# A fused four-layer block on one core: head 0's high parts loaded in two pieces, first maxima taken key chunk by key chunk

## The diff under test

In the projection block SyncE waits, after it has issued the stores of chunk 6, for those of the first seven chunks to land, and then loads head 0's high parts for the first 3584 tokens (EARLY) in ten DMAs. The stores of the last chunk come behind. In `attend` three more DMAs bring the last 512 tokens. The first round's 128 maxima are taken with the key chunk as the outer order; the 16 of the last key chunk come at the end and wait for those three DMAs. `q_high` and `k_high` are allocated in the enclosing scope, so that they exist in both blocks. Later heads are loaded whole, as before.

```diff
@@ -48,6 +48,7 @@
 INVERSE_AT = 27
 SLOTS = MAXES + 1
 MRING = 3
+EARLY = T - CH
 PRING = 8
 STATS = 5
 FINISH = 3
@@ -1255,12 +1256,33 @@
             bout = sb("bout", [P, D], stack=s7)
             V = sb("V", [P, KT, D], stack=s7)
             parts = nc.dram_tensor("qk_parts", (2, SPLITS, D, T), bf16, kind="Internal").ap()
-            project(wout, bout, V, parts)
+            q_high = sb("q_high", [P, 2, HALF], bf16, stack=s7)
+            k_high = sb("k_high", [P, 2, T], bf16, stack=s7)
+
+            def head_rows(which, part, h, tokens):
+                return parts[which, part, ds(h * HD, HD), tokens]
+
+            def both_rows(which, h, tokens):
+                return parts[which, 0:2, ds(h * HD, HD), tokens].rearrange("s d c -> d s c")
+
+            def load_high(sp, h, b, x, which, tokens, done):
+                rows = slice(x * ROW_TILE, (x + 1) * ROW_TILE)
+                if which == 0:
+                    q = q_high[rows, b, tokens.start - x * HALF:tokens.stop - x * HALF]
+                    sp.dma_start(q[0:32, :], both_rows(0, h, tokens)).then_inc(sem(done), 16)
+                    sp.dma_start(q[32:64:2, :], head_rows(0, 1, h, tokens)).then_inc(sem(done), 16)
+                    sp.dma_start(q[33:64:2, :], head_rows(0, 0, h, tokens)).then_inc(sem(done), 16)
+                else:
+                    k = k_high[rows, b, tokens]
+                    sp.dma_start(k[0:32, :], both_rows(1, h, tokens)).then_inc(sem(done), 16)
+                    sp.dma_start(k[32:64, :], both_rows(1, h, tokens)).then_inc(sem(done), 16)
+
+            project(wout, bout, V, parts, load_high)
             OT = sb("OT", [P, KD, T], stack=s7)
             sums = nc.dram_tensor("inverse_sums", (2, 4, CH), f32, kind="Internal").ap()
-            attend(V, OT, parts, sums, wout, bout)
-
-    def project(wout, bout, V, parts):
+            attend(V, OT, parts, sums, wout, bout, q_high, k_high, head_rows, load_high)
+
+    def project(wout, bout, V, parts, load_high):
 
         base, nbase = front
         front[0] += NCH + 1
@@ -1302,6 +1324,11 @@
                         stores(2 * i + 1)
                         chunk(2 * i + 3, 1)
                     stores(NCH - 2)
+                    for m in range(ITEMS):
+                        sp.wait_ge(sem(f"part_stored{m}"), 16 * (NCH - 1))
+                    for x in range(2):
+                        load_high(sp, 0, 0, x, 0, slice(x * HALF, min(EARLY, (x + 1) * HALF)), "early_loaded")
+                        load_high(sp, 0, 0, x, 1, slice(0, EARLY), "early_loaded")
                     stores(NCH - 1)
                     for m in range(ITEMS):
                         sp.wait_ge(sem(f"part_stored{m}"), 16 * NCH)
@@ -1424,16 +1451,14 @@
                         chunk(2 * i, 0)
                         chunk(2 * i + 1, 1)
 
-    def attend(V, OT, parts, sums, wout, bout):
+    def attend(V, OT, parts, sums, wout, bout, q_high, k_high, head_rows, load_high):
 
         SC, AV, MB = 0, 4, 5
         SLOT0 = MAXES + 1 + AHEAD
         ORDER = (0, 1, 4, 5, 2, 3, 6, 7)
         QM, QS, QR, QO = 10 * 16, 8 * 16, 2 * 16, 4 * 16
         with ExitStack() as s9:
-            q_high = sb("q_high", [P, 2, HALF], bf16, stack=s9)
             q_rest = sb("q_rest", [P, 2, HALF], bf16, stack=s9)
-            k_high = sb("k_high", [P, 2, T], bf16, stack=s9)
             k_rest = sb("k_rest", [P, 2, T], bf16, stack=s9)
             vst = sb("vst", [P, KT, 32], stack=s9)
             pb = sb("pb", [P, PRING, CH], stack=s9)
@@ -1452,6 +1477,10 @@
 
                 return m + (m > MAX_AT)
 
+            def first_order():
+                by_chunk = sorted(range(MAXES), key=lambda m: m // 2 % NCH)
+                return by_chunk
+
             def maximum_of(m):
 
                 return (m + AHEAD) % MAXES, m + AHEAD >= MAXES
@@ -1459,23 +1488,12 @@
             with nc.Block() as block:
                 @block.sync
                 def _(sp):
-                    def head_rows(which, part, h, tokens):
-                        return parts[which, part, ds(h * HD, HD), tokens]
-
-                    def both_rows(which, h, tokens):
-                        return parts[which, 0:2, ds(h * HD, HD), tokens].rearrange("s d c -> d s c")
-
                     everything = slice(0, T)
 
-                    def load_high(h, b):
+                    def load_head(h, b):
                         for x in range(2):
-                            q, k = q_high[x * ROW_TILE:(x + 1) * ROW_TILE, b, :], k_high[x * ROW_TILE:(x + 1) * ROW_TILE, b, :]
-                            mine = slice(x * HALF, (x + 1) * HALF)
-                            sp.dma_start(q[0:32, :], both_rows(0, h, mine)).then_inc(sem("high_loaded"), 16)
-                            sp.dma_start(q[32:64:2, :], head_rows(0, 1, h, mine)).then_inc(sem("high_loaded"), 16)
-                            sp.dma_start(q[33:64:2, :], head_rows(0, 0, h, mine)).then_inc(sem("high_loaded"), 16)
-                            sp.dma_start(k[0:32, :], both_rows(1, h, everything)).then_inc(sem("high_loaded"), 16)
-                            sp.dma_start(k[32:64, :], both_rows(1, h, everything)).then_inc(sem("high_loaded"), 16)
+                            load_high(sp, h, b, x, 0, slice(x * HALF, (x + 1) * HALF), "high_loaded")
+                            load_high(sp, h, b, x, 1, everything, "high_loaded")
 
                     def load_rest(h, b):
                         for x in range(2):
@@ -1515,7 +1533,7 @@
                         if h < H - 1:
                             sp.wait_ge(sem("score_done"), 8 * KT * h + 1)
                             sp.wait_ge(sem("high_loaded"), QM * (h + 1))
-                            load_high(h + 1, 1 - b)
+                            load_head(h + 1, 1 - b)
                             sp.wait_ge(sem("rest_loaded"), QS * (h + 1))
                             load_rest(h + 1, 1 - b)
                         if h:
@@ -1527,7 +1545,10 @@
                             shift_rows(2 * h + 2, 1 - b, 0)
 
                     sp.sem_inc(sem("out_placed"), 2 * QO)
-                    load_high(0, 0)
+                    sp.sem_inc(sem("high_loaded"), QM - 7 * 16)
+                    load_high(sp, 0, 0, 0, 1, slice(EARLY, T), "high_loaded")
+                    load_high(sp, 0, 0, 1, 1, slice(EARLY, T), "high_loaded")
+                    load_high(sp, 0, 0, 1, 0, slice(EARLY, T), "high_loaded")
                     load_rest(0, 0)
                     shift_rows(0, 0, 0)
                     for h in range(H):
@@ -1658,9 +1679,11 @@
                         i.then_inc(sem("av_done"), 1)
 
 
-                    pe.wait_ge(sem("high_loaded"), QM)
-                    for m in range(MAXES):
-                        maximum(m, 0, m, 0)
+                    pe.wait_ge(sem("early_loaded"), QM)
+                    for slot, m in enumerate(first_order()):
+                        if m // 2 % NCH == NCH - 1:
+                            pe.wait_ge(sem("high_loaded"), QM)
+                        maximum(slot, 0, m, 0)
                     turn_maxima(MAXES, 1)
                     for m in range(AHEAD):
                         maximum(MAXES + 1 + m, 0, m, 1)
@@ -1779,8 +1802,8 @@
                             if m == MAX_AT:
                                 save_rows(slot0, turn_of(m) + 1 if more else turn_of(MAXES - AHEAD), it + 1, phase)
 
-                    for m in range(MAXES):
-                        reduce_slot(0, m, m, 0)
+                    for slot, m in enumerate(first_order()):
+                        reduce_slot(0, slot, m, 0)
                     reduce_tiles(0, MAXES)
                     save_rows(0, MAXES, 0, 0)
                     for m in range(AHEAD):
```

## The computation

```python
x = x + _L1_attn_ref(_layernorm(x, axis=-1), w_qkv, w_out, b_out)

def _L1_attn_ref(x, w_qkv, w_out, b_out):
    q, k, v = ...                       # x @ w_qkv.T, split in heads
    q = _apply_rope(q, cos, sin)
    k = _apply_rope(k, cos, sin)
    scores = einsum('bhsd,bhtd->bhst', q, k) * SCALE
    attn = softmax(scores, axis=-1)
    out = einsum('bhst,bhtd->bhsd', attn, v)
    return einsum('bsd,ed->bse', out, w_out) + b_out
```

## Where the time went without the edit

| what | value |
|---|---|
| median of three runs | 4150.4 us |
| profiled execution: time, span | 4144.92 us, 4143.1 us |
| PE busy | 3893.7 us (94%) |
| DVE busy | 3254.6 us (79%) |
| ACT busy | 2512.5 us (61%) |
| POOL busy | 256.6 us (6%) |
| DVE L1750, the reduction of one maximum | 4096 times, 682 ns each |
| PE L1636, the matmul of one maximum | 4096 times, 388 ns each |

### One profiled run, no edit

One profiled execution on the slowest core, in us unless ns is written; L12 is line 12 of the kernel. 1 busy time (PEld: TensorE's weight loads), 2 busy tenths in 40 slices (PEclk: granted clock), 3 DMA queues, 4 the chain that ended last, 5 costly groups with the idle time before them and its releaser, 6 DMA issues. The chain is left out here.

```text
span 4143.1 us, 75808 instructions
## 1 busy us (share of the span) xinstructions
PE 3893.7 (94%) x25940; PEld 1530.6 (37%) x25940; DVE 3254.6 (79%) x5711; ACT 2512.5 (61%) x4705; POOL 256.6 (6%) x361
## 2 busy tenths in 40 slices
PE   8985998888799999999999999999999999999878
PEld 5653665555322222222222222222222222224546
DVE  3248443257799999999999999999999999973426
ACT  1243212114428888888888888888888888885202
POOL 0001000012800000000000000000000000000001
PEclk9997998889769999999999999999999999999979
DMA  3000003722410110101101101101101011002361
GB/s 98 0 0 0 0 0 122 286 81 66 130 24 5 28 28 8 28 16 21 28 5 28 31 5 28 32 5 28 28 9 28 7 30 28 5 9 78 146 269 41
DMA packets 85537, 187.66 MB, mean 45 GB/s; under 512 B 20472, under 2 KB 45592, under 8 KB 82248
## 3 DMA queue, kind: packets, MB, share of 16 engines
q1 hardware_dynamic: 85320, 184.35, 14.7%
HBM read 162.39 MB, written 17.04 MB: 43 GB/s over the span
## 5 line engine op out<-in xcount | busy, mean ns | idle before, releaser
L1750 DVE TENSOR_REDUCE mp<-ps 128x1 f32<-128x512 f32 x4096 | 2537.2, 682 | 51.3 <-PE ps L1636 33.9
L1555 ACT ACTIVATE pb<-ps 128x512 f32<-128x512 f32 x4096 | 2113.5, 602 | 545.4 <-PE ps L1701 545.2
L1636 PE MATMUL ps<-k_high,q_high 64*128 64x512 bf16 x4096 | 1437.9, 388 | 36.4 <-DMA k_high<-qk_parts 25.4
L1701 PE MATMUL ps<-q_high,k_high 64*128 64x512 bf16 x4096 | 1310.6, 379 | 0.0
L1696 PE MATMUL ps<-q_rest,k_rest 35*128 35x512 bf16 x4096 | 1225.2, 380 | 0.0
L1656 PE MATMUL ps<-pb,vst 128*32 128x512 f32 x8200 | 1092.6, 605 | 0.7 <-ACT pb L1555 0.7
L1696 PEld LDWEIGHTS ps<-q_rest,k_rest 35*128 35x128 bf16 x4096 | 305.3, 93 | 990.2 <-ACT pb L1555 839.2
L1636 PEld LDWEIGHTS ps<-k_high,q_high 64*128 64x128 bf16 x4096 | 383.4, 94 | 636.5 <-DVE mp L1750 492.9
L1701 PEld LDWEIGHTS ps<-q_high,k_high 64*128 64x128 bf16 x4096 | 382.9, 95 | 101.6 <-issue 0.3
L245 ACT ACTIVATE hT<-ps,b 128x512 f32<-128x512 f32 x128 | 88.0, 687 | 287.3 <-PE ps L269 287.3
L1656 PEld LDWEIGHTS ps<-pb,vst 128*32 128x32 f32 x8200 | 161.3, 108 | 236.3 <-ACT pb L1555 197.6
(11 more groups left out here) (324 smaller groups left out, 2497.7 us busy)
## 6 DMA issues: line engine op xcount, KB each, us to landing
ring<-in_e_W SPq DMA_DIRECT2D x12, 2048.0 KB, 21.4
ring_again<-in_e_W SPq DMA_DIRECT2D x12, 2048.0 KB, 21.3
k_high<-qk_parts SPq DMA_DIRECT2D x64, 256.0 KB, 4.2
ring<-in_e_Wg SPq DMA_DIRECT2D x6, 2048.0 KB, 23.6
qk_parts<-part SPq DMA_DIRECT2D x32, 384.0 KB, 2.6
ring_again<-in_e_Wg SPq DMA_DIRECT2D x6, 2048.0 KB, 23.1
k_rest<-qk_parts SPq DMA_DIRECT2D x64, 128.0 KB, 5.8
invb<-inverse_sums SPq DMA_DIRECT2D x32, 256.0 KB
```

Source lines behind the costliest of these rows:

```text
L1555: nc.scalar.activation(pb[:, (4 * kt + j) % PRING, :], ps[:, SC + j, :], ACT.Exp).then_inc(sem("exp_done"), 1)
L1636: nc.tensor.matmul(ps[:, bank(slot), :], q_high[rows, b, block:block + P], k_high[rows, b, c:c + CH], start=True, stop=True).then_inc(sem( ...
L1701: nc.tensor.matmul(ps[:, SC + j, :], k_high[r:r + ROW_TILE, b, keys], q_high[r:r + ROW_TILE, b, queries], start=False, stop=True).then_inc ...
L1750: nc.vector.tensor_reduce(mp[:, tile, c:c + 1], ps[:, MB + (k + phase) % MRING, :], AX.X, ALU.max).then_inc(sem("slot_used"), 1)
```

## Forecast, written ahead of the run

The prediction took an unoverlapped chain of last stores, block's end, ten loads, first maxima and round 0 as the bound. Taking off 11.0 us of loads, less about 0.8, gave 10.2 us: 4140 us, within 4133 to 4147 us.

## Measured

About level: a run takes 0.12% less time than it did.

| | before | after |
|---|---|---|
| median | 4148.9 us (22 runs) | 4142.67 us (22 runs, 4137.46 to 4151.06) |
| ratio | | 0.9988, 95% interval 0.9982 to 0.9993 |
| profiled execution: time, span | 4144.92, 4143.1 us | 4142.74, 4141.0 us |

The kernel is faster by 0.12%. By the ratio that is 4148.9 x 0.0012 = 5.0 us, with 2.9 to 7.5 us inside the interval. The two medians are 6.2 us apart. Forecast were 10 us and 4140 us; the time lies in the range of 4133 to 4147 us, the gain by the ratio is half of the forecast. The 22 times before lie in three groups some 5 us apart (9 at 4143.7 to 4145.2 us, 10 at 4148.2 to 4151.5, 3 at 4153.3 to 4154.6), so a median of few runs can move by as much as the gain.

A forecast was written before the change was run, and what follows sets the result against it.

The forecast's parts named there:

- What bounds the stage: Projection's end to round 0: last stores, block's end, ten loads and first maxima form an unoverlapped chain; loads take 11.0 us.
- What the order costs: First round's maxima: 128 matmuls and reductions stay, 0.60 us each; last key chunk wanted 67 us in, long after its loads.
- What the loads cost the last stores: Projection's end: the last store may queue behind the early loads, estimated at 0 to 2 us.
- That the gain reaches the end undiminished: From round 0 on: nothing behind its start waits on a fixed time, so the 10.2 us should reach the end.
- The odds: Whole kernel's time: chances of faster by over 0.2% 0.68, within 0.2% 0.29, slower 0.03.

## Review

### Why the prediction was half right

**What bounds the stage: right.** The prediction said that the projection's last stores, the ten loads of head 0's high parts and the first maxima follow each other with nothing beside them, and that the loads can leave this chain. They did: TensorE's first maximum came 5.52 us behind the end of GpSimd's last split instead of 14.52 us. This is the main cause of the measured 5.0 us (interval 2.9 to 7.5). With the early loads kept and the old order of the maxima restored, the kernel took 4142.5 us, the same as the changed one at 4142.67; with the new order alone it took 4149.3 us, the same as before.

**What the order costs: right.** 128 maxima took 77.3 us before and after, at VectorE's 0.60 us each, and no late load was waited for. The late loads are seven DMAs, not the three that the prediction names; their issue was over 4.5 us after the block's start, and the first maximum that needs them comes about 67 us into the stage.

**What the loads cost the last stores: the first size that was off.** The prediction let them hold the block's end back by 0 to 2 us and put 0.8 us into its sum. It was 1.7 us: SyncE issued the last store within 0.6 us of the split, as forecast, but it and its neighbours went out right behind ten loads, and the next block started 5.19 us behind the split instead of 3.49 us. TensorE's first maximum begins another 0.3 us into the block, so 2.0 us of the loads' 11.0 stay on the chain, and 9.0 are won. With the loads issued one chunk sooner the last stores took 2.6 to 2.7 us again, the 3.48 us were back, the local gain was 10.7 us, and the kernel took 4139.1 us, 10.8 us less than before. The Trainium skill, "DMA: Bandwidth & Descriptors", section "Queues, rings and completion order", says that on each DMA engine the descriptors of one ring are taken up in ring order; the trace agrees, in that the projection's last four stores, behind the loads, took 4.1 to 4.5 us from issue to landing, where before they took 2.6 to 2.7, and shows no more than that.

**That the gain reaches the end undiminished: the step that failed.** The sum said 11.0 less 0.8, 10.2 us (the start of the maxima that the prediction gave, 1102.0 us instead of 1112.5, makes it 10.5), and that nothing behind round 0 takes any of it. The stage gave 9.0 us, the times 5.0. A shift of this chain as such is passed on: with the ten loads made three times the stage was 21.0 us longer and the kernel 19.5 us slower (12.9 to 25.7), and with the loads one chunk sooner 10.7 us became 10.8. But in the changed kernel the attention, from round 0's first matmul to its last stores, took 2586.4 us instead of 2584.9, and 2587.5 us where the early loads went with the old order; in the four other kernels that were traced it took 2584.4 to 2585.3 us. So 1.5 and 2.6 us are lost there, by one trace of each. About 1 us of it is lost at the attention's end, where a small store took 2.51 us instead of 1.42 until the load behind it could go. Why, and whether the early loads cause it, is not shown: the same store, made 32 times in each, ranges from 1.4 us to more than 4 in all of them.

**What stays open.** 9.0 - 1.5 = 7.5 us is the upper end of the interval of the times, 9.0 - 2.6 = 6.4 us lies within it; what is missing from there to 5.0 us can be scatter. The two profiled executions can't decide it: in the layers behind the attention, which the change doesn't touch, the changed kernel was 1.5 us quicker, so that both took 2937.8 us from round 0 to the end. The clock is another place to look. In the changed kernel round 0 runs its first 4 us at the lower clock (matmuls of 0.63 us, then 0.38), with TensorE in the maxima, which VectorE paces, before it:

```profile
1204.89 0.63 PE L1719 MATMUL ps<-q_rest,k_rest 35*128 35x512 bf16 x1
...
1207.44 0.39 PE L1719 MATMUL ps<-q_rest,k_rest 35*128 35x512 bf16 x1
```

With the loads sooner and one more store to wait for, that stretch was 1 us. But the profiled execution of the kernel before had 4 us of it as well, so in this pair it explains none of the loss; the most that the traces show between one case and the other is 1.5 us, read at the ninth low-part matmul of the round.

**The odds.** 0.68 stood for faster by over 0.2%, 0.29 for within 0.2%. It was 0.12%. With runs of one kernel over a span of 11 to 14 us, a forecast of 10 us against a bound of 8.3 left room for less than 2 us of losses; the gain of the stage came out 1.2 us short of the sum, and the attention took 1.5 us or more besides. That the time still lies in the range is in part luck: the forecast started from a median of three runs, 4150.4 us, 1.5 us above that of 22, and the range was 14 us wide for a gain of 10.

### What to carry to other kernels

A load taken off a chain between two stages is worth what lies between the last producer's end and the first consumer, measured on both sides, and at most that; here the stage won 9.0 of 11.0 us, and the times 5.0. Put such loads far enough ahead of the last stores of the stage: one chunk sooner, with a smaller first piece, gave back the 1.7 us that they cost the stores. Where executions differ by more than the gain, compare a stage's own length across traces, and let many runs judge the total.

### What the runs showed of the hardware

Stores issued right behind ten loads landed later: the projection's last four took 4.1 to 4.5 us from issue to landing instead of 2.6 to 2.7, and the next block started 1.7 us later. With the loads one chunk sooner it was the four stores of the chunk before that took 3.7 to 4.6 us, and the last four took 2.6 to 2.7 again.

A small store that is waited for has no fixed time in one program. From the store of the inverse sums to the load behind it, the kernel before took between 1.42 and 4.62 us in its 32 places, and the six others likewise, up to 5.24. The last of them took 2.51 and 2.50 us in the two kernels with 3584 tokens loaded early and 1.40 to 1.42 in the five others; one trace of each doesn't tell whether that belongs to the program.

The same instructions ahead of the change ended between 1097.97 and 1106.55 us in seven executions, with TensorE's granted clock at 1.00 in a stretch of one and at 0.50 in the same stretch of another, after 30 us of which TensorE had been busy for 19.4 us in the one and 20.5 us in the other. The projection's main part took the same time in all: 67.0 us between its first store and its last load of the rope tables.
